# DLRM tower with pairwise bilinear products: the layer outputs of a pair set one slot apart, and four doubles turned by VectorE from a stage

## The chip, the cores and the metric

The kernel runs on one NeuronCore of a Trainium2 chip. Its engines are TensorE (PE), VectorE (DVE), ScalarE (ACT), GpSimd (POOL) and SyncE (SP), which here only issues transfers. The metric is the device time of one execution in microseconds, as the median of the runs.

## The reference, cut to what matters

```python
# ids: 2048 x 32, one table of 64-wide rows for each of the 32 fields
e = jnp.stack([tbl_f[ids[:, f]] for f in range(32)], axis=1)      # 2048 x 32 x 64
rows, cols = np.triu_indices(32, k=1)                             # 496 pairs
p, q = e[:, rows, :], e[:, cols, :]
pij = jnp.einsum('bpe,dpe,bpd->bp', p, kernel, q)                 # one 64 x 64 bilinear form a pair
z = pij @ W.T + b                                                 # 496 -> 256
h = jnp.concatenate([z, dense_ctx], axis=1)                       # 272
h = jnp.maximum(h @ W_top1 + b_top1, 0.0)                         # 512
h = jnp.maximum(h @ W_top2 + b_top2, 0.0)                         # 256
y = h @ W_top3                                                    # 2048 x 1
```

All of it is float32.

## The kernel before

The batch of 2048 is cut into four **chunks** of 512 rows (four tiles of 128). The 32 fields go in 16 **doubles** of two fields, so one double is 128 wide. GpSimd gathers the embeddings of a double with 8 indirect transfers (line 506), 128 batch rows on partitions. All products want the transposed form `emb_t[:, j, :]`: 128 embedding values of the double on partitions, 512 batch columns.

There are two ways to `emb_t` in chunks 1 to 3.

- **Squares**, for doubles 0 to 2 and 7 to 15: SP writes the double to DRAM (`move`, line 457) and reads it back in four transfers so that 32 x 32 squares lie in their final places (line 462), into the same SBUF buffer `emb`. VectorE then turns each square in one instruction (`turn_squares`, line 694).
- **Turns**, for the batched doubles 3 to 6 (`BATCH_DOUBLES`), whose untransposed rows in `emb_first` are needed as well: TensorE transposes two doubles in eight 128 x 128 pieces into one entry of the PSUM ring (line 764), and ScalarE copies 1024 columns out to `emb_t` (line 550).

The work of a chunk is made of 92 **slots** and 32 **batches**. A slot (L794) is a group of matmuls of one double `m` against the operands of another double `j`, into one entry (two banks) of the PSUM ring `bilinear`; VectorE multiplies it by `emb_t[:, j]` into `prod` (L672; the four slots a chunk within doubles take four half instructions, L669). A batch (L808) is the same for one tile of 128 rows against all four batched doubles at once; VectorE multiplies it (L683), and ScalarE reduces it (L601). Every two slots, TensorE sums four blocks of `prod` over partitions (**sum**, L835). A `join` (L819) at the chunk's end turns the reduced batches in.

The dense layers of chunk i run inside chunk i + 1: seven **layer outputs** (L878), of four matmuls each but the last with two. Outputs come in pairs 0 and 1, 2 and 3, 4 and 5, each pair in one ring entry, and 6 alone.

The order of all this is one list, `PROGRAM`, built by `program()`; each engine walks it and takes its own kinds of steps. Tables say behind which slot a step comes:

```python
TURNS_EARLY = {90: 3}                      # turn of doubles 3, 4 of the next chunk
TURNS = {6: 5}                             # turn of doubles 5, 6 of this chunk
SQUARES_EARLY = {80: 0, 82: 1, 84: 2}
SQUARES = {8: 7, 16: 8, 21: 9, 25: 10, 29: 11, 34: 12, 38: 13, 50: 14, 58: 15}
LAYERS = (10, 21, 25, 38)                  # pairs of outputs of the chunk before
```

The PSUM ring has three entries (`RING`), used in turn by slots, batches, turns and layer outputs. A use starts on TensorE only when the use three before it has been read out (`ring_free`): by VectorE for slots and batches, by ScalarE for turns and outputs. The first slot or batch of a row `m` waits in `row_ready` until double `m` and all below it are in `emb_t`. SP's queue is in order: all moves of chunk i + 1, double by double, then the output of chunk i.

Of the kernel before, what the change touches and what calls it, by code (L numbers as in the profile page):

```python
# [15 lines left out]
P = 128  # L16
# [76 lines left out]
TURNS_EARLY = {90: 3}  # L93
TURNS = {6: 5}
# [128 lines left out]
def program():  # L223
# [4 lines left out]
    for at, (kind, i, which) in enumerate(ALL_UNITS):  # L228
# [8 lines left out]
        if kind == "slot":  # L237
# [8 lines left out]
            if i + 1 < NCHUNKS and which in TURNS_EARLY:  # L246
                steps.append(("turn", i + 1, (TURNS_EARLY[which], 2)))
            if i > 0 and which in TURNS:
                steps.append(("turn", i, (TURNS[which], 2)))
            if i > 0 and which in LAYERS:  # L250
                first = 2 * LAYERS.index(which)
                steps += [("layer", i - 1, k) for k in range(first, min(first + 2, NOUTS))]
# [28 lines left out]
SQUARES_USE = {step[1:]: n for n, step in enumerate(step for step in PROGRAM if step[0] == "squares")}  # L281
BATCH_USE = {step[1:]: n for n, step in enumerate(step for step in PROGRAM if step[0] == "batch")}
# [8 lines left out]
def by_squares(i, j):  # L291

    return j >= FIRST_SQUARE if i == 0 else j not in BATCH_DOUBLES
# [7 lines left out]
def build(nc, moved, tables, ids, looked_ids, dense_t, k_slots, w_cols, l0_b, w_top1, b_top1, w_top2, b_top2, w_top3, out):  # L301
# [6 lines left out]
    with ExitStack() as ctx:  # L308
# [15 lines left out]
        batch_sums = sb("batch_sums", [P, 4, HALVES, P])  # L324
        ids_sb = sb("ids_sb", [P, BATCH // P, NUM_FIELDS], i32)
# [51 lines left out]
        s_moved = [sem(f"s_moved{j}") for j in OTHER_DOUBLES]  # L377
        s_squares = sem("s_squares")
# [53 lines left out]
        def _(sp):  # L432
# [20 lines left out]
            def move(i, j):  # L453

                at = OTHER_DOUBLES.index(j)
                sp.wait_ge(*gathered(i, j))
                sp.dma_start(moved[at].rearrange("(t p) d -> p t d", p=P),
                             emb[:, at, :, :, :].rearrange("p t f e -> p t (f e)")).then_inc(s_written, 16)
                sp.wait_ge(s_written, 16 * next(writes))
                to = emb[:, at, :, :, :].rearrange("p t f e -> p (t f e)").rearrange("p (b d) -> p b d", d=SQUARE)  # L460
                for n in range(0, P, SQUARE):
                    sp.dma_start(to[n:n + SQUARE],  # L462
                                 moved[at].rearrange("(b p) d -> p b d", p=SQUARE)[:, :, n:n + SQUARE]
                                 ).then_inc(s_moved[at], 16)
# [488 lines left out]
```

## Time and profile before

| | |
|---|---|
| median of 3 runs | 774.14 us (773.98 to 776.79) |
| the profiled execution | 775.19 us |
| its span, first to last instruction | 773.4 us |
| busy: TensorE, VectorE, ScalarE, GpSimd | 739.6, 642.8, 531.6, 472.7 us |
| share of the chain that ended last: TensorE, GpSimd, issue, VectorE | 63%, 14%, 11%, 10% |
| granted TensorE clock, mean | 0.991 |

The profile is of one execution. The span leaves out what lies before the first and behind the last instruction, so it is a little shorter than the execution's own time. A timeline row gives the start of a group of like instructions, then its length until the last one's end; since instructions overlap, the distance between the starts of two rows says better what one costs than its length. What stands in square brackets is idle time of that engine just before the row, and who ended it.

### The profile page before, as it was taken

The numbers are of one execution on the slowest core, as the hardware profiler recorded it, in microseconds if no ns is written. First come the engines' busy times: TensorE is split into PE (matmuls) and PEld (weight loads), VectorE is DVE, ScalarE is ACT, GpSimd is POOL, SyncE is SP. The second block draws the span as 40 slices with busy tenths as digits, with TensorE's granted clock in tenths as the row PEclk, the third lists the DMA queues.
The fourth block names the chain that finished last, engine by engine and source line by source line (L and its number), as shares of the span: only waits on it lengthen the run. The fifth ranks groups of instructions, "written<-read, shape, count | busy, mean of one in ns | idle before, by whom it ended". The sixth has DMA issues, their size and how long they took to land.

```text
span 773.4 us, 28990 instructions
## 1 busy us (share of the span) xinstructions
PE 739.6 (96%) x11356; PEld 259.1 (34%) x11356; DVE 642.8 (83%) x619; ACT 531.6 (69%) x4156; POOL 472.7 (61%) x502
## 2 busy tenths in 40 slices
PE   4998779999999999999999999999999999999998
PEld 1332213333234332333233332333333332333333
DVE  4586769999977769999995769999995859999960
ACT  0101768999944669999922669998941669999952
POOL 6777777777777777777777777777777730000000
PEclk9999988999999999999999999999999999999999
DMA  7931234343124334441144333421344430000000
GB/s 206 394 94 29 55 82 84 76 82 65 29 44 81 75 78 84 83 84 29 30 82 85 80 78 78 82 43 28 59 81 85 82 70 4 3 2 3 3 4 0
DMA packets 133562, 52.91 MB, mean 68 GB/s; under 512 B 100329, under 2 KB 123113, under 8 KB 132913
## 3 DMA queue, kind: packets, MB, share of 16 engines
q1 hardware_dynamic: 115256, 32.00, 17.8%
q0 software_dynamic: 15872, 16.28, 10.7%
q10 hardware_dynamic: 2296, 2.77, 1.2%
q8 instruction: 89, 1.46, 0.8%
q14 instruction: 49, 0.39, 0.2%
HBM read 39.73 MB, written 11.28 MB: 66 GB/s over the span
## 4 chain that ended last, share of the span: by engine, by line
PE 63%; POOL 14%; issue 11%; DVE 10%; DMA 2%; ACT 0%; SPq 0%; DVEq 0%; POOLq 0%
PE bilinear L794 28%; PE sums L835 14%; PE bilinear L808 11%; PE bilinear L878 10%; POOL emb_first L506 7%; POOL emb L506 7%; DVE prod L672 5%; DVE batch_prod L683 2%; DVE prod L669 2%; DVE emb_t L694 1%; DMA moved<-emb 1%; DMA emb<-table,ids_sb 1%; DMA emb<-moved 1%; PE sums L819 0%; SPq L462 0%
## 5 line engine op out<-in xcount | busy, mean ns | idle before, releaser
L601 ACT ACTIVATE batch_prod<-batch_prod 128x64 f32<-128x64 f32 x2048 | 489.6, 244 | 44.2 <-DVE batch_prod L683 44.0
L672 DVE TENSOR_TENSOR prod<-bilinear,emb_t 128x1024 f32<-128x1024 f32 x352 | 415.3, 1213 | 63.4 <-PE bilinear L794 55.2
L506 POOL DMA_INDIRECT emb<-table,ids_sb x368 | 348.9, 948 | 116.0 <-issue 108.0
L601 ACT ACTIVATION_READ_ACCUMULATOR batch_prod<-batch_prod 128x1 f32 x2048 | 389.6, 190 | 0.0
L794 PE MATMUL bilinear<-emb_t,k_sb 64*32 64x512 f32 x5888 | 373.5, 596 | 15.6 <-DVE emb_t L694 5.3
L835 PE MATMUL sums<-prod,row_sel 64*32 64x512 f32 x2944 | 197.7, 592 | 2.3 <-DVE prod L672 1.8
L794 PEld LDWEIGHTS bilinear<-emb_t,k_sb 64*32 64x32 f32 x5888 | 105.7, 106 | 232.2 <-issue 139.9
L683 DVE TENSOR_TENSOR batch_prod<-bilinear,emb_first 128x1024 f32<-128x1024 f32 x128 | 155.0, 1211 | 4.3 <-PE bilinear L808 4.0
L506 POOL DMA_INDIRECT emb_first<-table,ids_sb x128 | 123.1, 962 | 38.9 <-issue 37.1
L808 PE MATMUL bilinear<-k_sb,emb_t 64*32 64x512 f32 x2048 | 138.6, 596 | 0.5 <-DVE prod L669 0.5
L835 PEld LDWEIGHTS sums<-prod,row_sel 64*32 64x32 f32 x2944 | 57.7, 108 | 105.8 <-issue 95.0
L808 PEld LDWEIGHTS bilinear<-k_sb,emb_t 64*32 64x32 f32 x2048 | 38.8, 107 | 74.2 <-issue 41.9
L878 PE MATMUL bilinear<-sums_sb,w_comb_sb 128*128 128x512 f32 x128 | 56.7, 597 | 0.0
L582 ACT ACTIVATE h_sb<-bilinear,b_comb_sb 128x512 f32<-128x512 f32 x16 | 11.0, 687 | 61.2 <-PE bilinear L878 61.2
L550 ACT ACTIVATE emb_t<-bilinear 128x512 f32<-128x512 f32 (+1 forms) x15 | 11.5, 766 | 54.5 <-PE bilinear L764 49.5
L669 DVE TENSOR_TENSOR prod<-bilinear,emb_t 64x512 f32<-64x512 f32 x64 | 44.1, 689 | 1.9 <-PE bilinear L794 0.7
L694 DVE STREAM_TRANSPOSE emb_t<-emb 128x512 f32<-128x512 f32 x43 | 30.1, 701 | 15.9 <-DMA emb<-moved 15.8
L878 PEld LDWEIGHTS bilinear<-sums_sb,w_comb_sb 128*128 128x128 f32 x128 | 23.7, 190 | 32.3 <-issue 29.5
L561 ACT ACTIVATE sums_sb<-sums 128x512 f32<-128x512 f32 x16 | 8.7, 595 | 32.1 <-PE sums L819 24.5
L878 PE MATMUL bilinear<-h_sb,w_sb 128*128 128x512 f32 x64 | 28.4, 597 | 0.0
L719 PE MATMUL bilinear<-prod,batch_prod 125*32 125x512 f32 x128 | 17.5, 662 | 10.1 <-DVE prod L638 10.0
L586 ACT ACTIVATE sums_sb<-bilinear,b_sb 128x512 f32<-128x512 f32 x8 | 5.5, 687 | 26.5 <-PE bilinear L878 26.5
(34 smaller groups left out, 90.0 us busy)
## 6 DMA issues: line engine op xcount, KB each, us to landing
moved<-emb SPq DMA_DIRECT2D x43, 256.0 KB
emb<-moved SPq DMA_DIRECT2D x172, 64.0 KB
emb<-table,ids_sb POOLq DMA_INDIRECT x368
emb_first<-table,ids_sb POOLq DMA_INDIRECT x128
k_sb<-k_slots SPq DMA_DIRECT2D x2, 896.0 KB, 13.7
k_sb<-k_slots SPq DMA_DIRECT2D x1, 1600.0 KB, 17.6
k_sb<-k_slots SPq DMA_DIRECT2D x1, 1408.0 KB, 13.8
k_sb<-k_slots SPq DMA_DIRECT2D x1, 1088.0 KB, 10.3
```

The lines of the kernel that those rows point to most:

```text
L506: nc.gpsimd.indirect_dma_start(fields_of(i, j, t)[:, f % 2, :], None, tables[f], bass.IndirectOffsetOnAxis(ap=ids_sb[:, start + t, f:f + 1 ...
L550: nc.scalar.activation(emb_t[:, j:j + several, 0:n], bilinear[:, bank:bank + several, 0:n], ACT.Copy).then_inc(s_emb_t, 1)
L601: last = nc.scalar.activation(products, products, ACT.Copy, accum_out=batch_sums[:, t, half, row + f:row + f + 1])
L669: last = nc.vector.tensor_tensor(prod[rows, at + half, 0:n], bilinear[rows, bank + half, 0:n], emb_t[by, double, 0:n], ALU.mult)
L672: last = nc.vector.tensor_tensor(prod[:, at:at + 2, 0:n], bilinear[:, bank:bank + 2, 0:n], emb_t[:, j:j + 1, 0:n].to_broadcast([P, 2, n]), ...
L683: nc.vector.tensor_tensor(batch_prod[:, use % BATCH_PRODS, :, :], bilinear[:, bank:bank + 2, :], first.to_broadcast([P, 2, COLS]), ALU.mul ...
L694: nc.vector.transpose(emb_t[:, j, :], emb[:, at, :, :, :].rearrange("p t f e -> p (t f e)")).then_inc(s_squares, 1)
L719: last = nc.tensor.matmul(bilinear[col:col + QUARTER, bank, :], tables_sb[0:TABLE_PARTS, f, k, e:e + QUARTER], one_hot[0:TABLE_PARTS, n % ...
L794: last = nc.tensor.matmul(bilinear[col:col + QUARTER, bank + row // EMB, 0:n], k_sb[row:row + EMB, operand, col:col + QUARTER], emb_t[row: ...
L808: last = nc.tensor.matmul(bilinear[col:col + QUARTER, bank + row // EMB, :], emb_t[row:row + EMB, m, t * P + col:t * P + col + QUARTER], k ...
L835: last = nc.tensor.matmul(sums[32 * b:32 * b + 32, half, 0:n], row_sel[rows, 31 - pos:63 - pos], prod[rows, at + b, 0:n], start=pos == 0, ...
L878: last = nc.tensor.matmul(layer_bank(i, k)[0:weights.shape[1], 0:n], weights, x, start=term == 0, stop=term == LAYER_TERMS[k] - 1)
```

## The change

Two things are changed.

The second output of each pair comes one slot later than the first: outputs 0 and 1 behind slots 10 and 11, 2 and 3 behind 21 and 22, 4 and 5 behind 25 and 26. Both still lie in the ring entry that the first one takes.

The batched doubles 3 to 6 of chunks 1 to 3 no longer go by TensorE and ScalarE. SP moves them through DRAM as it moves the others, but reads them back into a new buffer `stage` of one double, because `emb_first` must stay as it was gathered. VectorE turns the squares out of `stage`. As there is one stage, the read of a batched double waits until the square turn of the one before has ended. The squares of doubles 3, 4, 5 and 6 come behind slots 85 and 89 of the chunk before and behind slots 3 and 7; that of double 7 goes from slot 8 to slot 10. SP's queue stays in order of doubles.

```diff
-TURNS_EARLY = {90: 3}
-TURNS = {6: 5}
-SQUARES_EARLY = {80: 0, 82: 1, 84: 2}
-SQUARES = {8: 7, 16: 8, 21: 9, 25: 10, 29: 11, 34: 12, 38: 13, 50: 14, 58: 15}
-LAYERS = (10, 21, 25, 38)
+SQUARES_EARLY = {80: 0, 82: 1, 84: 2, 85: 3, 89: 4}
+SQUARES = {3: 5, 7: 6, 10: 7, 16: 8, 21: 9, 25: 10, 29: 11, 34: 12, 38: 13, 50: 14, 58: 15}
+LAYERS = {10: 0, 11: 1, 21: 2, 22: 3, 25: 4, 26: 5, 38: 6}
...
+STAGED = [use for use in SQUARES_USE if use[1] in BATCH_DOUBLES]
...
 def by_squares(i, j):
-    return j >= FIRST_SQUARE if i == 0 else j not in BATCH_DOUBLES
+    return i > 0 or j >= FIRST_SQUARE
...
+        stage = sb("stage", [P, COLS])
...
             def move(i, j):
-                at = OTHER_DOUBLES.index(j)
                 sp.wait_ge(*gathered(i, j))
-                sp.dma_start(moved[at].rearrange("(t p) d -> p t d", p=P),
-                             emb[:, at, :, :, :].rearrange("p t f e -> p t (f e)")).then_inc(s_written, 16)
+                sp.dma_start(moved[j].rearrange("(t p) d -> p t d", p=P),
+                             fields_of(i, j, slice(None)).rearrange("p t f e -> p t (f e)")).then_inc(s_written, 16)
                 sp.wait_ge(s_written, 16 * next(writes))
-                to = emb[:, at, :, :, :].rearrange("p t f e -> p (t f e)").rearrange("p (b d) -> p b d", d=SQUARE)
+                if j in BATCH_DOUBLES:
+                    to, landed = stage[:], s_staged
+                    if STAGED.index((i, j)) > 0:
+                        sp.wait_ge(s_squares, SQUARES_USE[STAGED[STAGED.index((i, j)) - 1]] + 1)
+                else:
+                    at = OTHER_DOUBLES.index(j)
+                    to, landed = emb[:, at, :, :, :].rearrange("p t f e -> p (t f e)"), s_moved[at]
+                to = to.rearrange("p (b d) -> p b d", d=SQUARE)
                 for n in range(0, P, SQUARE):
...
-                    for j in OTHER_DOUBLES:
+                    for j in range(DOUBLES):
                         move(i + 1, j)
...
             def turn_squares(i, j):
-                at = OTHER_DOUBLES.index(j)
-                dve.wait_ge(s_moved[at], 16 * (P // SQUARE) * (i + by_squares(0, j)))
+                if j in BATCH_DOUBLES:
+                    dve.wait_ge(s_staged, 16 * (P // SQUARE) * (STAGED.index((i, j)) + 1))
+                    source = stage[:]
...
-                        pe.wait_ge(s_squares, max(SQUARES_USE[i, d] for d in OTHER_DOUBLES if d <= m) + 1)
-                        if m >= BATCH_DOUBLES[0]:
-                            pe.wait_ge(s_emb_t, max(TURN_OF[i, d] for d in BATCH_DOUBLES if d <= m) + 1)
+                        pe.wait_ge(s_squares, max(SQUARES_USE[i, d] for d in range(m + 1)) + 1)
```

TensorE from slot 5 of chunk 3 to slot 12 (slot matmuls write `bilinear` from `emb_t`, sums write `sums`; x8 is one slot or one sum). Before:

```order
L794 MATMUL bilinear<-emb_t,k_sb 32x512 x8
L835 MATMUL sums<-prod,row_sel 32x512 x8
L794 MATMUL bilinear<-emb_t,k_sb 32x512 x8
L764 MATMUL bilinear<-ident,emb_first 128x128 x8
L794 MATMUL bilinear<-emb_t,k_sb 32x512 x8
L835 MATMUL sums<-prod,row_sel 32x512 x8
L794 MATMUL bilinear<-emb_t,k_sb 32x512 x16
L835 MATMUL sums<-prod,row_sel 32x512 x8
L794 MATMUL bilinear<-emb_t,k_sb 32x512 x8
L878 MATMUL bilinear<-sums_sb,w_comb_sb 128x512 x8
L794 MATMUL bilinear<-emb_t,k_sb 32x512 x8
L835 MATMUL sums<-prod,row_sel 32x512 x8
```

And in the change, the same slots:

```order
L798 MATMUL bilinear<-emb_t,k_sb 32x512 x8
L839 MATMUL sums<-prod,row_sel 32x512 x8
L798 MATMUL bilinear<-emb_t,k_sb 32x512 x16
L839 MATMUL sums<-prod,row_sel 32x512 x8
L798 MATMUL bilinear<-emb_t,k_sb 32x512 x16
L839 MATMUL sums<-prod,row_sel 32x512 x8
L798 MATMUL bilinear<-emb_t,k_sb 32x512 x8
L882 MATMUL bilinear<-sums_sb,w_comb_sb 128x512 x4
L798 MATMUL bilinear<-emb_t,k_sb 32x512 x8
L882 MATMUL bilinear<-sums_sb,w_comb_sb 128x512 x4
L839 MATMUL sums<-prod,row_sel 32x512 x8
L798 MATMUL bilinear<-emb_t,k_sb 32x512 x8
```

The turn is gone, and one slot stands between the two outputs (x4 each).

VectorE at the end of chunk 2, from square 2 behind slot 84 to slots 86 to 89, slot 90 (64x512 x4) and the first slots of chunk 3. Before:

```order
L694 STREAM_TRANSPOSE emb_t<-emb 128x512
L683 TENSOR_TENSOR batch_prod<-bilinear,emb_first 128x1024
L672 TENSOR_TENSOR prod<-bilinear,emb_t 128x1024 x5
L669 TENSOR_TENSOR prod<-bilinear,emb_t 64x512 x4
L672 TENSOR_TENSOR prod<-bilinear,emb_t 128x1024 x5
L669 TENSOR_TENSOR prod<-bilinear,emb_t 64x512 x4
L672 TENSOR_TENSOR prod<-bilinear,emb_t 128x1024 x4
L694 STREAM_TRANSPOSE emb_t<-emb 128x512
```

And in the change:

```order
L701 STREAM_TRANSPOSE emb_t<-emb 128x512
L685 TENSOR_TENSOR batch_prod<-bilinear,emb_first 128x1024
L674 TENSOR_TENSOR prod<-bilinear,emb_t 128x1024
L701 STREAM_TRANSPOSE emb_t<-stage 128x512
L674 TENSOR_TENSOR prod<-bilinear,emb_t 128x1024 x4
L701 STREAM_TRANSPOSE emb_t<-stage 128x512
L671 TENSOR_TENSOR prod<-bilinear,emb_t 64x512 x4
L674 TENSOR_TENSOR prod<-bilinear,emb_t 128x1024 x5
L701 STREAM_TRANSPOSE emb_t<-stage 128x512
L671 TENSOR_TENSOR prod<-bilinear,emb_t 64x512 x4
L674 TENSOR_TENSOR prod<-bilinear,emb_t 128x1024 x3
L701 STREAM_TRANSPOSE emb_t<-stage 128x512
```

Four square turns have come in, behind slots 85, 89, 3 and 7, all from the stage.

SP in the change, moves of doubles 4 to 7 of chunk 3 (a move is one write, then a read in four transfers):

```order
L452 DMA moved<-emb_first 128x4x128 [waits s_gathered_first1_4]
L464 DMA stage<-moved 32x16x32 [waits s_squares,s_written]
L464 DMA stage<-moved 32x16x32 x3
L452 DMA moved<-emb_first 128x4x128 [waits s_gathered_first1_5]
L464 DMA stage<-moved 32x16x32 [waits s_squares,s_written]
L464 DMA stage<-moved 32x16x32 x3
L452 DMA moved<-emb_first 128x4x128 [waits s_gathered_first1_6]
L464 DMA stage<-moved 32x16x32 [waits s_squares,s_written]
L464 DMA stage<-moved 32x16x32 x3
L452 DMA moved<-emb 128x4x128 [waits s_gathered7]
L464 DMA emb<-moved 32x16x32 [waits s_written]
```

The reads into the stage now wait for a square turn (`s_squares`), and double 7 stands behind them; before, doubles 4 to 6 were not in this queue and no read waited for VectorE.

## Rows read from the trace of the kernel before

**Rows 1.** One chunk: us; busy PE, PEld, DVE, ACT, POOL (instructions); clock, DMA share, GB/s
```profile
408.80:586.40 177.60, 176.24 (x2803) 61.70 (x2797) 156.25 (x149) 131.66 (x1037) 134.29 (x143) 1.00 0.35 70
```

**Rows 2.** TensorE in order of time: start us, us, engine, line, operation
```profile
565.15 1.07 PE L794 MATMUL bilinear<-emb_t,k_sb 64*32 64x512 f32 x16
566.15 1.09 PE L764 MATMUL bilinear<-ident,emb_first 128*128 128x128 f32 x8
...
568.05 1.06 PE L835 MATMUL sums<-prod,row_sel 64*32 64x512 f32 x16
569.72 1.95 PE L794 MATMUL bilinear<-emb_t,k_sb 64*32 64x512 f32 x32 [0.60 <-DVE prod L669]
...
585.38 1.06 PE L794 MATMUL bilinear<-emb_t,k_sb 64*32 64x512 f32 x16
586.38 7.13 PE L878 MATMUL bilinear<-sums_sb,w_comb_sb 128*128 128x512 f32 x16
593.44 1.09 PE L794 MATMUL bilinear<-emb_t,k_sb 64*32 64x512 f32 x16
594.32 1.06 PE L835 MATMUL sums<-prod,row_sel 64*32 64x512 f32 x16
...
646.60 1.06 PE L835 MATMUL sums<-prod,row_sel 64*32 64x512 f32 x16
...
650.04 1.06 PE L835 MATMUL sums<-prod,row_sel 64*32 64x512 f32 x16
```

**Rows 3.** VectorE in order of time, the same stretch
```profile
559.29 0.69 DVE L694 STREAM_TRANSPOSE emb_t<-emb 128x512 f32<-128x512 f32 x1
559.91 1.18 DVE L683 TENSOR_TENSOR batch_prod<-bilinear,emb_first 128x1024 f32<-128x1024 f32 x1
561.02 5.73 DVE L672 TENSOR_TENSOR prod<-bilinear,emb_t 128x1024 f32<-128x1024 f32 x5
566.78 2.80 DVE L669 TENSOR_TENSOR prod<-bilinear,emb_t 64x512 f32<-64x512 f32 x4
569.61 1.23 DVE L672 TENSOR_TENSOR prod<-bilinear,emb_t 128x1024 f32<-128x1024 f32 x1
571.19 2.36 DVE L672 TENSOR_TENSOR prod<-bilinear,emb_t 128x1024 f32<-128x1024 f32 x2 [0.35 <-PE bilinear L794]
573.70 2.36 DVE L672 TENSOR_TENSOR prod<-bilinear,emb_t 128x1024 f32<-128x1024 f32 x2 [0.16 <-PE bilinear L794]
576.22 2.80 DVE L669 TENSOR_TENSOR prod<-bilinear,emb_t 64x512 f32<-64x512 f32 x4 [0.16 <-PE bilinear L794]
...
580.43 1.23 DVE L672 TENSOR_TENSOR prod<-bilinear,emb_t 128x1024 f32<-128x1024 f32 x1 [0.16 <-PE bilinear L794]
582.46 1.23 DVE L672 TENSOR_TENSOR prod<-bilinear,emb_t 128x1024 f32<-128x1024 f32 x1 [0.80 <-PE bilinear L794]
584.19 1.23 DVE L672 TENSOR_TENSOR prod<-bilinear,emb_t 128x1024 f32<-128x1024 f32 x1 [0.51 <-PE bilinear L794]
...
594.71 1.23 DVE L672 TENSOR_TENSOR prod<-bilinear,emb_t 128x1024 f32<-128x1024 f32 x1 [6.43 <-PE bilinear L794]
596.42 1.23 DVE L672 TENSOR_TENSOR prod<-bilinear,emb_t 128x1024 f32<-128x1024 f32 x1 [0.49 <-PE bilinear L794]
...
645.53 2.34 DVE L672 TENSOR_TENSOR prod<-bilinear,emb_t 128x1024 f32<-128x1024 f32 x2
647.79 1.21 DVE L683 TENSOR_TENSOR batch_prod<-bilinear,emb_first 128x1024 f32<-128x1024 f32 x1
```

**Rows 4.** SP's queue in order of time, moves of double 7, chunks 1 and 3
```profile
229.44 0.38 SPq L457 DMA_DIRECT2D moved<-emb  x1
232.21 1.90 SPq L462 DMA_DIRECT2D emb<-moved  x4
...
552.45 3.32 SPq L462 DMA_DIRECT2D emb<-moved  x4
```

**Rows 5.** VectorE where chunk 1 turns double 7
```profile
236.05 0.71 DVE L694 STREAM_TRANSPOSE emb_t<-emb 128x512 f32<-128x512 f32 x1 [6.41 <-DMA emb<-moved]
```

More of the change, by code:

```diff
@@ L245, in program @@
                 steps.append(("squares", i + 1, SQUARES_EARLY[which]))
[L246 to L249, printed above, removed]
             if i > 0 and which in LAYERS:
-                first = 2 * LAYERS.index(which)
-                steps += [("layer", i - 1, k) for k in range(first, min(first + 2, NOUTS))]
+                steps.append(("layer", i - 1, LAYERS[which]))
         else:
@@ L377, in build @@
         s_moved = [sem(f"s_moved{j}") for j in OTHER_DOUBLES]
+        s_staged = sem("s_staged")
         s_squares = sem("s_squares")
@@ L686, in turn_squares @@
             def turn_squares(i, j):
-                at = OTHER_DOUBLES.index(j)
-                dve.wait_ge(s_moved[at], 16 * (P // SQUARE) * (i + by_squares(0, j)))
+                if j in BATCH_DOUBLES:
+                    dve.wait_ge(s_staged, 16 * (P // SQUARE) * (STAGED.index((i, j)) + 1))
+                    source = stage[:]
+                else:
+                    at = OTHER_DOUBLES.index(j)
+                    dve.wait_ge(s_moved[at], 16 * (P // SQUARE) * (i + by_squares(0, j)))
+                    source = emb[:, at, :, :, :].rearrange("p t f e -> p (t f e)")
                 if i > 0:
@@ L693, in turn_squares @@
                     dve.wait_ge(s_batch_prod, BATCH_USE[i - 1, (j, CHUNKS[i - 1][1] - 1)] + 1)
-                nc.vector.transpose(emb_t[:, j, :], emb[:, at, :, :, :].rearrange("p t f e -> p (t f e)")
-                                    ).then_inc(s_squares, 1)
+                nc.vector.transpose(emb_t[:, j, :], source).then_inc(s_squares, 1)
             for kind, i, which in PROGRAM:
@@ L948 @@
     out = nc.dram_tensor("out", (1, BATCH), mybir.dt.float32, kind="ExternalOutput").ap()
-    moved = nc.dram_tensor("moved", (len(OTHER_DOUBLES), COLS, P), mybir.dt.float32, kind="Internal").ap()
+    moved = nc.dram_tensor("moved", (DOUBLES, COLS, P), mybir.dt.float32, kind="Internal").ap()
     build(nc, moved, tables, ids, looked_ids, dense_t, k_slots, w_cols, l0_b, w_top1, b_top1, w_top2, b_top2, w_top3, out)
```

4 lines of the change are left out of this document (2 added, 2 removed).

## The prediction

> **What bounds the kernel now.** I read each engine's busy time in one chunk, then both engines in order of time where the change cuts in, then SP's queue. In one whole chunk of 177.6 us, taken from layer 0 to layer 0, TensorE has 176.2 us of work and VectorE 156.3 [rows 1]. So TensorE looks like the bound, with 21 us to spare on VectorE.
>
> That average hides two regimes. A slot or a batch costs VectorE 1.13 us from start to start (two slots from 645.53 to 647.79 take 2.26 [rows 3]). On TensorE two slots, one batch and one sum together take 650.04 - 646.60 = 3.44 us, 0.86 each [rows 2]; VectorE has three of these steps to do, 3.39 us. The two engines are level, and each 0.62 us square turn of VectorE (559.29 to 559.91 [rows 3]) or wider step tips the balance to it. The last slots of a chunk show this: from 559.29 to 570.8 VectorE has no gap at all, and TensorE waits 0.60 us for slot 90 (its row at 569.72 [rows 2]). After that TensorE leads again: VectorE is idle for 0.35, 0.16, 0.16, 0.16, 0.80 and 0.51 us between 570.8 and 585, 2.14 us in all, and for 6.43 us during the first pair of layer outputs [rows 3].
>
> **Part 1: three boundaries lose two turns each on TensorE.** A turn with its switch costs 568.05 - 565.15 = 2.90 us for slot, turn, slot, less two slots of 0.86: 1.18 us [rows 2]. Two of them at three chunk boundaries are 7.08 us of TensorE time. Six evictions leave ScalarE too; nothing on the path waits for it here, so they count as nothing.
>
> **Part 2: VectorE gets four square turns per boundary instead.** 4 x 0.62 = 2.48 us each boundary. What this does depends on which regime they land in. I take the boundary into the last chunk, whose rows stand here; the one before it repeats it, and the first has two batches more in the tail.
>
> Squares 3 (after slot 85) and 4 (after slot 89) land where VectorE has no gap. Slot 90 is then done at 569.61 + 1.24 = 570.85 us. The turn behind slot 90 used up one of the ring's three entries; without it, it is slot 1 of the new chunk, not slot 0, that has to wait for slot 90. It starts at about 570.99, against 569.72 + 0.86 = 570.58 before: TensorE is 0.41 us *later* although its first turn is gone. The first turn buys nothing because VectorE was binding there.
>
> From slot 1 to layer 0 TensorE leads, and here the second turn's 1.18 us comes off. Layer 0 starts at 586.38 + 0.41 - 1.18 = 585.61. Does VectorE keep up? Its ring entry must be free, which means slot 8 multiplied: from 570.85, five slots (5.65), square 5 (0.62), slot 4 (a slot of four pieces, 2.83 as slot 90 from 566.78 to 569.61 [rows 3]), three slots (3.39), square 6 (0.62), slot 8 (1.13) give 585.09. It does, with 0.5 us left: squares 5 and 6 lie in the 2.14 us of idle time and cost nothing. If that idle time were smaller by 0.5 us they would show. Net gain: 0.77 us per boundary, 2.3 us in all.
>
> By the Trainium skill (VectorE: DVE Perf Modes, section "Rules for kernel authors"), a 128x128 transpose belongs on TensorE when PSUM will do as the destination. What the rows say of the price: 1.18 / 2 = 0.59 us of TensorE for a double [rows 2] against 0.62 us of VectorE [rows 3], so neither is cheaper, and the stretch decides. By the rule as it stands the sum would be the last of the rivals below, 783 us.
>
> **Part 3: the second output one slot later.** No work goes, but a layer output is entered and left twice. Entering costs 586.38 - 585.38 - 0.86 = 0.14 us, leaving 594.32 - 593.44 - 0.86 = 0.02 [rows 2]. Three pairs are split in each of three chunks: 9 x 0.16 = 1.4 us lost. The gain would be VectorE's idle time inside a pair: with a slot in the middle it does that slot's 1.13 us during the second output. This only pays if VectorE binds right behind the pair, and it does not: behind the pair it waits again, 0.49 us at 596.42 [rows 3]. Gain taken as nothing.
>
> **Part 4: moves and the stage.** Twelve more moves (12 writes, 48 reads) run on SP's queue. Doubles 3 to 6 now share one stage, so each one's read waits for the square turn of the double before, and everything behind it on SP (double 7 first) waits too. From the first read's issue to VectorE's start takes 236.05 - 232.21 = 3.84 us; the issue of four reads took 1.90 us there and 3.32 us at 552.45, so up to 5.26 us [rows 4, 5]. The tightest place is square 4: between squares 3 and 4 are four slots, 4.52 us. At 3.84 nothing waits; at 5.26 VectorE, which binds there, waits some 0.8 us at two boundaries (the first has two batches more between them), 1.6 us. I take 0, nearer to the usual issue, and keep 1.6 for the range. Square 5 has 2.83 + 5 x 1.13 = 8.5 us, square 6 has 2.83 + 3 x 1.13 = 6.2 us. Double 7: SP leaves stage read 6 some 2 us after square 5, then needs 2.77 us for the write (229.44 to 232.21 [rows 4]) and 3.84 for the read, 8.6 us; square 5 to slot 10 is 2.83 + 6 x 1.13 + 0.62 = 10.2 us. The first user of double 7 on TensorE is a batch behind slot 12, with both outputs in front of it, 9 us later. That also covers chunk 1, where double 7 arrives at 236.05 whatever is done: VectorE's wait of 6.41 us [rows 5] stays hidden behind layers 0 and 1, as now.
>
> **The sum.** -2.3 + 1.4 + 0 = -0.9 us. The profiled execution took 775.19 us (span 773.4), so it would take 774.3; the runs' median is 774.14, 1.05 below it. **Forecast: 773.2 us.** A measurement of this kernel can tell about 0.5%, 3.9 us, from no change.
>
> **Rivals.**
> - *The turns' time comes back in full* (faster). If VectorE's lack of gaps in the tail is only its queue being kept full by TensorE, squares 3 and 4 cost nothing and 7.08 - 1.44 = 5.6 us are gained: 768.5 us. For it: TensorE is busy 176.2 of 177.6 us. Against: TensorE's wait of 0.60 us for slot 90.
> - *The split pays* (faster). Were VectorE the bound behind every pair, each of nine splits would give up to 1.13 us: 10.2 - 1.4 + 2.3 = 11.1, 763.0 us. Against: 0.49 us of idle time behind the pair.
> - *The stage turns round too slowly* (slower). Squares 4, 5 and 6 share one buffer. If a read needs 7.5 us from square to square (more reads on SP, gathers beside them), VectorE stands 3.0 us at square 4 at two boundaries, 0.8 at the first and 1.3 us at each square 6, 10.7 us in all: 784 us. It starts to cost at 4.5 us, and passes 0.5% at about 6.5. Against: the longest that the rows allow is 5.26.
> - *VectorE binds the whole boundary*, the rule's case (slower). All four squares are on the path and neither turn's time is used: 3 x 2.48 + 1.4 = +8.9, 783.0 us. Against: the 2.14 us of idle time.
> - *A part does nothing*: without the split, -2.3 (771.8); both are inside the likeliest case.
>
> **How the numbers follow.** Likeliest case 0.76; turns in full 0.16; split pays 0.02; slow stage 0.04; VectorE binds all 0.02. The likeliest case alone runs from 771.7 (0.5 us more won at each boundary) to 776.0 (1.6 us of stage waits, and a median that sits 1 us higher, as the runs' own do). To hold 8 in 10 the range takes in the edge of the first rival: 768.8 to 776.4. Faster by over 0.5% (below 770.3): 0.16 + 0.02 = 0.18. Slower: 0.06. Same: 0.76.
>
> **What would show it.** TensorE: no transposes after the first chunk; the layer outputs as rows of 8 with one slot between, 1.00 and 0.88 us around each. VectorE: 55 square turns instead of 43, no gap from slot 80 to slot 91, TensorE waiting about 0.8 us for slot 90 at slot 1. Chunk to chunk 177.3 us instead of 177.6. No wait of VectorE for a read into the stage above 0.8 us. The forecast is wrong if VectorE shows gaps in the tail (then the turns count in full), if TensorE waits for square 5 or 6, or if the idle time behind the outputs is gone.

## The result, and the profile after

The change is slower: 779.09 us, the median of 20 runs (775.3 to 783.16), against 774.74 for the kernel before in 20 runs beside them. The ratio is 1.0049, with an interval of 1.0036 to 1.0063, so it lost some 3.8 us (2.8 to 4.9); the two medians lie 4.35 us apart. The forecast was 773.2, and its range ended at 776.4.

The profiled execution took 778.09 us, with a span of 776.0, against 775.19 and 773.4 before. It is 1.0 us under its median, so the profile shows 2.6 of the 3.8 us. Busy: TensorE 736.1, VectorE 648.3 us, so TensorE lost work and VectorE gained some, as planned. 55 square turns are there, 12 of them from the stage.

The same stretch as in [rows 1], layer 0 to layer 0 of the last two chunks, by the view of windows with the same columns:

```profile
408.14:586.10 177.96, 174.90 (x2788) 59.59 (x2781) 158.36 (x153) 129.94 (x1035) 134.70 (x143) 1.00 0.38 76
```

TensorE's work fell by 1.34 us, but the chunk grew from 177.60 to 177.96; 177.3 was forecast. The clock is 1.00 in both, so these 0.36 us are work and waits.

TensorE in order of time through the last boundary (answers to [rows 2]; L798 slots, L839 sums, L882 layers):

```profile
564.37 1.09 PE L798 MATMUL bilinear<-emb_t,k_sb 64*32 64x512 f32 x16 [0.63 <-DVE prod L674]
...
568.68 1.07 PE L798 MATMUL bilinear<-emb_t,k_sb 64*32 64x512 f32 x16
571.48 1.09 PE L798 MATMUL bilinear<-emb_t,k_sb 64*32 64x512 f32 x16 [1.73 <-DVE prod L671]
...
585.10 1.07 PE L798 MATMUL bilinear<-emb_t,k_sb 64*32 64x512 f32 x16
586.10 3.70 PE L882 MATMUL bilinear<-sums_sb,w_comb_sb 128*128 128x512 f32 x8
589.73 1.09 PE L798 MATMUL bilinear<-emb_t,k_sb 64*32 64x512 f32 x16
590.75 3.70 PE L882 MATMUL bilinear<-sums_sb,w_comb_sb 128*128 128x512 f32 x8
594.38 1.09 PE L839 MATMUL sums<-prod,row_sel 64*32 64x512 f32 x16
595.26 1.06 PE L798 MATMUL bilinear<-emb_t,k_sb 64*32 64x512 f32 x16
```

No turn stands in it. Slot 1 waits for slot 90 (1.73 us, with 0.63 a little earlier), nothing waits for squares 5 and 6, and layer 0 starts at 586.10.

The two outputs carry a number that the rows of before did not hold apart. From a single output to the slot behind it are 589.73 - 586.10 = 3.63 us. A pair lasted 593.44 - 586.38 = 7.06 us [rows 2]. With p for an output's own work and x for the way out of it, 2p + x = 7.06 and p + x = 3.63: p = 3.43, x = 0.20. Splitting a pair adds this 0.20, the 0.14 of entering (590.75 - 589.73 - 0.86 = 0.16 here) and 0.02 behind: **0.36 us, not 0.16**. That p is not an assumption of this split: at its end the kernel before has four outputs in a row, 762.37 - 748.63 = 13.74 us (rows further down), 3.43 to 3.44 each.

VectorE over the same stretch (answers to [rows 3]; L701 square turns, L671 the four pieces of slot 90):

```profile
559.65 0.69 DVE L701 STREAM_TRANSPOSE emb_t<-emb 128x512 f32<-128x512 f32 x1
...
562.51 0.69 DVE L701 STREAM_TRANSPOSE emb_t<-stage 128x512 f32<-128x512 f32 x1
563.12 4.58 DVE L674 TENSOR_TENSOR prod<-bilinear,emb_t 128x1024 f32<-128x1024 f32 x4
567.80 0.71 DVE L701 STREAM_TRANSPOSE emb_t<-stage 128x512 f32<-128x512 f32 x1
568.54 2.79 DVE L671 TENSOR_TENSOR prod<-bilinear,emb_t 64x512 f32<-64x512 f32 x4
571.37 5.75 DVE L674 TENSOR_TENSOR prod<-bilinear,emb_t 128x1024 f32<-128x1024 f32 x5
577.03 0.70 DVE L701 STREAM_TRANSPOSE emb_t<-stage 128x512 f32<-128x512 f32 x1
...
591.14 1.23 DVE L674 TENSOR_TENSOR prod<-bilinear,emb_t 128x1024 f32<-128x1024 f32 x1 [2.46 <-PE bilinear L798]
596.51 1.23 DVE L674 TENSOR_TENSOR prod<-bilinear,emb_t 128x1024 f32<-128x1024 f32 x1 [4.14 <-PE bilinear L798]
...
599.08 2.36 DVE L674 TENSOR_TENSOR prod<-bilinear,emb_t 128x1024 f32<-128x1024 f32 x2 [0.22 <-PE bilinear L798]
```

VectorE has no gap from square 2 to the outputs. It stands still 2.46 and 4.14 us around them, where it stood 6.43 before, and is idle again behind them (0.22). So the slot in the middle bought nothing, as forecast.

Only one square in this execution waits for its read, in chunk 2. VectorE, and SP at the same place:

```profile
384.40 0.69 DVE L701 STREAM_TRANSPOSE emb_t<-stage 128x512 f32<-128x512 f32 x1
385.01 4.58 DVE L674 TENSOR_TENSOR prod<-bilinear,emb_t 128x1024 f32<-128x1024 f32 x4
389.84 0.71 DVE L701 STREAM_TRANSPOSE emb_t<-stage 128x512 f32<-128x512 f32 x1 [0.25 <-DMA stage<-moved]
```

```profile
385.17 2.75 SPq L464 DMA_DIRECT2D stage<-moved  x4
```

From where VectorE goes on behind square 3 (385.01) to the start of square 4 the stage took 4.83 us, 4.67 of them from the first read's issue. The sum had 3.84 with 5.26 as its bound.

The last place is one that the prediction did not look at, the end of the kernel. The clock there, by windows:

```profile
749.40:752.90 3.50, 3.50 (x8) 1.83 (x8) 0.00 (x0) 1.08 (x2) 0.00 (x0) 0.56 0.02 5
748.00:778.00 30.00, 25.81 (x76) 10.96 (x60) 0.00 (x0) 5.80 (x9) 0.00 (x0) 0.92 0.00 1
```

And TensorE's rows around it, of the change and then of the kernel before:

```profile
747.60 1.09 PE L839 MATMUL sums<-prod,row_sel 64*32 64x512 f32 x16 [1.79 <-DVE prod L674]
748.62 1.62 PE L823 MATMUL sums<-ident,batch_sums 128*128 128x128 f32 x8
750.04 15.10 PE L882 MATMUL bilinear<-sums_sb,w_comb_sb 128*128 128x512 f32 x32
```

```profile
746.68 1.09 PE L835 MATMUL sums<-prod,row_sel 64*32 64x512 f32 x16 [1.79 <-DVE prod L672]
747.70 1.09 PE L819 MATMUL sums<-ident,batch_sums 128*128 128x128 f32 x8
748.63 13.90 PE L878 MATMUL bilinear<-sums_sb,w_comb_sb 128*128 128x512 f32 x32
762.37 7.03 PE L878 MATMUL bilinear<-h_sb,w_sb 128*128 128x512 f32 x16
```

The granted clock is 0.56 over the first of these windows and 0.50 inside it, from 749.10 to 752.40, which is the lower of its two levels (1.2 and 2.4 GHz), and the same work takes (1.62 - 1.09) + (15.10 - 13.90) = 1.7 us longer. In both executions TensorE had waited 1.79 us just before; only one lost its clock.

**Where the 2.6 us of the profile come from.** Splits +3.2 (9 x 0.36), boundaries about -2.4, this clock stretch +1.7: +2.5. By stretches: layer 0 of chunk 1 starts 0.82 us earlier than before (229.93 against 230.75; two executions of one kernel differ there by up to 1 us), the next two chunks take 0.19 and 0.36 us more (178.21 and 177.96 against 178.02 and 177.60), and from the last layer 0 to the end it is 189.90 against 187.02 us, 2.88 more, 1.08 of it splits and 1.7 the clock. In a whole chunk the boundary wins 0.72 (1.08 - 0.36) and the three splits give 1.08 back.

### The profile page after: what moved, and what is told of

Same layout as the page of the kernel before. It is cut to its first block, busy times and chain, and to the rows that moved or that the text cites. A ratio compares the mean times of both kernels' runs of the same rounds, so it can differ in the third digit from the quotient of the medians.

```text
span 776.0 us, 28971 instructions
## 1 busy us (share of the span) xinstructions
PE 736.1 (95%) x11308; PEld 255.0 (33%) x11308; DVE 648.3 (84%) x631; ACT 526.6 (68%) x4150; POOL 472.0 (61%) x502
## 4 chain that ended last, share of the span: by engine, by line
PE 66%; DVE 12%; POOL 10%; issue 10%; DMA 1%; ACT 0%; SPq 0%; DVEq 0%; POOLq 0%
PE bilinear L798 29%; PE sums L839 15%; PE bilinear L882 11%; PE bilinear L812 11%; DVE prod L674 6%; POOL emb L508 6%; POOL emb_first L508 4%; DVE batch_prod L685 2%; DVE prod L671 2%; DVE emb_t L701 1%; PE sums L823 1%; SPq L464 0%; ACT sums_sb L563 0%; DMA emb<-table,ids_sb 0%; DMA stage<-moved 0%
## 5 line engine op out<-in xcount | busy, mean ns | idle before, releaser
L798 PE MATMUL bilinear<-emb_t,k_sb 64*32 64x512 f32 x5888 | 372.3, 595 | 21.2 <-DVE prod L671 7.3
L839 PE MATMUL sums<-prod,row_sel 64*32 64x512 f32 x2944 | 198.1, 592 | 2.3 <-DVE prod L674 1.8
L798 PEld LDWEIGHTS bilinear<-emb_t,k_sb 64*32 64x32 f32 x5888 | 106.7, 106 | 239.5 <-issue 140.7
L839 PEld LDWEIGHTS sums<-prod,row_sel 64*32 64x32 f32 x2944 | 56.9, 107 | 106.2 <-issue 95.8
L882 PE MATMUL bilinear<-sums_sb,w_comb_sb 128*128 128x512 f32 x128 | 59.5, 612 | 0.0
L671 DVE TENSOR_TENSOR prod<-bilinear,emb_t 64x512 f32<-64x512 f32 x64 | 44.1, 688 | 1.6 <-PE bilinear L798 0.5
L701 DVE STREAM_TRANSPOSE emb_t<-emb 128x512 f32<-128x512 f32 x43 | 30.1, 700 | 14.7 <-DMA emb<-moved 14.6
L552 ACT ACTIVATE emb_t<-bilinear 128x512 f32<-128x512 f32 x9 | 5.4, 596 | 44.7 <-PE bilinear L770 39.7
L882 PEld LDWEIGHTS bilinear<-sums_sb,w_comb_sb 128*128 128x128 f32 x128 | 23.8, 194 | 35.2 <-issue 30.5
L882 PE MATMUL bilinear<-h_sb,w_sb 128*128 128x512 f32 x64 | 29.2, 602 | 0.0
```

What stands on the lines that cost most here:

```text
L671: last = nc.vector.tensor_tensor(prod[rows, at + half, 0:n], bilinear[rows, bank + half, 0:n], emb_t[by, double, 0:n], ALU.mult)
L701: nc.vector.transpose(emb_t[:, j, :], source).then_inc(s_squares, 1)
L798: last = nc.tensor.matmul(bilinear[col:col + QUARTER, bank + row // EMB, 0:n], k_sb[row:row + EMB, operand, col:col + QUARTER], emb_t[row: ...
L839: last = nc.tensor.matmul(sums[32 * b:32 * b + 32, half, 0:n], row_sel[rows, 31 - pos:63 - pos], prod[rows, at + b, 0:n], start=pos == 0, ...
L882: last = nc.tensor.matmul(layer_bank(i, k)[0:weights.shape[1], 0:n], weights, x, start=term == 0, stop=term == LAYER_TERMS[k] - 1)
```

## The experiments

What had to be told apart: the price of a split (0.16 or 0.36 us), the gain at a boundary, and what was left over. For that two explanations stood against each other, the granted clock and the single stage. The expectations, quoted as they were written, name explanations by letters; A and C are the clock, B and S the stage. None of the kernels leaves any of the computation out. Ratios are to runs of the kernel before on the same chip, with their intervals; the **chunk** is the stretch of [rows 1], 177.60 there and 177.96 in the change.

| kernel | stages | outputs | median us, runs | ratio | chunk us | mean clock |
|---|---|---|---|---|---|---|
| before again | - | pairs | 774.63, 11 | 1.000 (0.999 to 1.001) | 177.58 | 0.9917 |
| the change | 1 | split | 779.09, 20 | 1.0049 (1.0036 to 1.0063) | 177.96 | 0.9896 |
| split only | - | split | 783.98, 6 | 1.0105 (1.0086 to 1.0123) | 178.62 | 0.9890 |
| split, square 7 late | - | split | 777.31, 12 | 1.0031 (1.0022 to 1.0040) | 178.54 | 0.9927 |
| squares only | 1 | pairs | 774.64, 12 | 1.000 (0.9988 to 1.0013) | 176.97 | 0.9897 |
| four stages | 4 | split | 775.96, 12 | 1.0016 (1.0006 to 1.0026) | 177.65 | 0.9908 |
| four stages, pairs | 4 | pairs | 772.77, 10 | 0.9967 (0.9953 to 0.9981) | 176.85 | 0.9917 |
| one turn kept | 1 | pairs | 770.99, 6 | 0.995 (0.9934 to 0.9965) | 176.45 | 0.9917 |
| late squares | 4 | pairs | 769.85, 6 | 0.993 (0.9915 to 0.9945) | 175.85 | 0.9923 |
| wide stage | 1 | split | 775.45, 12 | 0.9999 (0.9988 to 1.0011) | 177.61 | 0.9914 |
| tight stage | 1 | split | 783.65, 4 | 1.011 (1.0094 to 1.0127) | 181.16 | 0.9885 |

**The kernel before once more**, no edit, for how time follows clock without the change.

> The kernel before, once more, to see how far its time spreads and at which granted clock. Theory A (part of the loss is lost clock: stretches of TensorE at half speed, which the changed kernel has more of): ratio 1.000, and over its runs a higher time goes with a lower mean clock, about 1.7 us for each 0.0022 of clock (one stretch of 3.41 us at half speed, as the clock row of 748 to 778 us in the changed kernel's trace). Theory B (the spread of the changed kernel, 775.3 to 783.2 us, comes from its reads into the one stage buffer): ratio 1.000, and time and clock have little to do with each other.

Measured: 774.63 us, no difference. Its runs at a mean clock of 0.989, 0.991 and 0.993 lie only about 1 us apart, less than 1.7 us a step: a miss for the plain form of the clock explanation. In the kernel before, the clock is low at 70 to 120 us, around idle times of TensorE of 2.40, 4.28 and 4.99 us, so it likely costs little there. The change's own 20 runs do go with the clock: the five at 0.993 average 776.1 us, the three at 0.985 781.3. These 5.2 us are most of what 0.008 of the clock would be worth if TensorE bound throughout (6.2 us).

**The split alone.** The kernel before with

```diff
-LAYERS = (10, 21, 25, 38)
+LAYERS = {10: 0, 11: 1, 21: 2, 22: 3, 25: 4, 26: 5, 38: 6}
...
```

> Only the second output of each pair is moved one slot back; turns and squares stay as before. My new reading of the change's trace: a single output costs 3.63 us plus 0.14 us to enter, a pair 7.06 plus 0.14, so each of the nine splits costs 0.36 us, not 0.16: +3.2 us, 778.0. The prediction's own term would give +1.4 us. Rival (the split pays, VectorE binds behind a pair): -7 us or more. If the lost clock of the changed kernel comes with the splits, there is some 1.7 us more on top in some runs, at a lower mean clock.

Measured: 783.98 us, 8.1 us above before by the ratio, and slower than the whole change. The chunk grew by 1.02, three splits at 0.34; that was expected, the rest was not. It lies in chunk 1, which takes 183.62 us (232.28 to 415.90) against 178.02, in these rows of TensorE and of VectorE and this window:

```profile
232.28 3.70 PE L877 MATMUL bilinear<-sums_sb,w_comb_sb 128*128 128x512 f32 x8
239.37 1.96 PE L793 MATMUL bilinear<-emb_t,k_sb 64*32 64x512 f32 x16 [3.39 <-DVE prod L671]
```

```profile
237.40 0.71 DVE L693 STREAM_TRANSPOSE emb_t<-emb 128x512 f32<-128x512 f32 x1 [6.22 <-DMA emb<-moved]
```

```profile
239.30:242.70 3.40, 3.33 (x18) 0.99 (x19) 2.15 (x2) 0.00 (x0) 2.49 (x4) 0.55 0.45 106
```

Double 7 reaches VectorE at 237.40, and square 7 stands behind slot 8 there. Slot 11 now lies between the outputs and needs the ring entry of slot 9, which stands behind square 7: TensorE waits 3.39 us, where layer 1 used to cover it. Slot 11 starts 7.09 us after layer 0, against 3.63 in the change, and at the end of the wait the clock falls, to 0.50 from 239.00 to 242.30 (slot and output take 1.89 and 4.15 us instead of 1.02 and 3.63): 3.46 + 1.39 = 4.85 us at this place, and 5.6 - 1.0 = 4.6 over the chunk. So the move of square 7 from slot 8 to slot 10 is no side matter of the change: without it the split is far dearer.

**The split with square 7 late.** The same, and `SQUARES = {10: 7, 16: 8, ...}`.

> The kernel before with split outputs, as the split-only kernel, and square 7 moved from slot 8 to slot 10. In the split-only kernel TensorE waited 3.39 us in chunk 1 for slot 11 to come into the ring, because slot 9 stood behind square 7, whose data arrive at 236 us. If that wait and the 3.4 us stretch at half clock right behind it were all that went beyond the price of a split (0.36 us each, 3.2 us), this kernel takes 778 to 778.5, 5.5 us less than split-only. If splitting costs in another way, it stays near 784.

Measured: 777.31 us, +2.4 (1.7 to 3.1); the chunk grew by 0.94, 0.31 us for each split. By the ratios it is 5.7 us faster than with square 7 behind slot 8. Its profile has no such wait, so that is what the wait with its clock stretch cost, and 4.85 of it was read from rows. The time is a little under what was expected (778 to 778.5), and 3.2 us for the splits lies just above the interval; its mean clock is the highest of all kernels.

**The squares alone**, the change with its outputs in pairs again:

```diff
-LAYERS = {10: 0, 11: 1, 21: 2, 22: 3, 25: 4, 26: 5, 38: 6}
+LAYERS = {10: (0, 1), 21: (2, 3), 25: (4, 5), 38: (6,)}
...
```

> Only doubles 3 to 6 by way of the stage and VectorE; the outputs stay in pairs. Prediction's term: -0.77 us at each of three boundaries, -2.3 us, 772.4. If the single stage buffer holds VectorE up in runs that the one profile does not show: +1 to +2 us and a wide spread. If the square turns bring the lost clock: about -0.6 us, at a mean clock 0.002 below that of before.

Measured: 774.64 us, no difference from before, though its chunk is 0.63 us shorter. The split thus costs 0.0049 of the time, 3.8 us (give or take 1.4, as both ratios have their intervals), and some 2 us of the boundaries' gain are missing. The profile has one wait of 0.24 us for the stage, and a stretch of low clock at the end of the kernel like the change's, with the same 15.10 us for the last four outputs of the first layer: in this one execution it takes back most of three boundaries' 0.63.

**Four stages.** The change with a buffer for each of doubles 3 to 6 (three in `h1_sb`, free at that time), so that no read waits for the square of the double before:

```diff
+        stages = [h1_sb[:, 1, :], h1_sb[:, 2, :], h1_sb[:, 3, :], stage[:]]
...
-                    to, landed = stage[:], s_staged
-                    if STAGED.index((i, j)) > 0:
-                        sp.wait_ge(s_squares, SQUARES_USE[STAGED[STAGED.index((i, j)) - 1]] + 1)
+                    at = BATCH_DOUBLES.index(j)
+                    to, landed = stages[at], s_staged[at]
...
```

> The whole change, but each of doubles 3 to 6 has a buffer of its own (three of them in h1_sb, which is free between output 5 and the next chunk's output 0), so no read waits for a square turn and double 7 does not wait behind them on SP. If the stage's turnaround were the loss: 3 us less than the changed kernel, and a narrow spread. If splits and lost clock are the loss: as the changed kernel, +3 to +4.5 us against before, with the same spread.

Measured: 775.96 us, 1.0016, against 1.0049 with one stage: 2.6 us less (give or take 1.3). In its profile the clock is 0.72 from 214 to 220, behind this wait for slot 90 at slot 1:

```profile
213.49 1.09 PE L804 MATMUL bilinear<-emb_t,k_sb 64*32 64x512 f32 x16 [2.09 <-DVE prod L676]
```

**Four stages and pairs**, both edits. This is the boundary term of the prediction by itself.

> Doubles 3 to 6 by VectorE from four buffers, outputs in pairs. Against the squares-only kernel (one stage, 774.6 us) it takes away the wait of a read for the square turn before it. Theory S (the shared stage costs time in many runs, as changed kernel against four stages showed, 3 us): 1 to 3 us below squares-only, 772 to 773.5, near the predicted -2.3. Theory C (only lost clock ate the gain): as squares-only, 774.6. Against the four-stage kernel with split outputs (775.96) it is 9 splits of 0.36 us less: 772.7.

Measured: 772.77 us, 0.9967, which is -2.55 us (-3.6 to -1.5). The chunk is 0.75 shorter. Against the kernel before it, it shows the split again (0.0049, 3.8 us), though by the chunks (177.65 and 176.85) a split costs only 0.27 us; against squares only, the single stage again (0.0033, 2.6 us, give or take 1.5).

**One turn kept.** Pairs, doubles 3 and 4 turned by TensorE behind slot 90 as before, only 5 and 6 by squares from one stage:

```diff
-SQUARES_EARLY = {80: 0, 82: 1, 84: 2, 85: 3, 89: 4}
+TURNED = (3, 4)
+TURNS_EARLY = {90: 3}
+SQUARES_EARLY = {80: 0, 82: 1, 84: 2}
...
```

> Doubles 3 and 4 are turned by TensorE behind slot 90 as before; only 5 and 6 go by the stage. Outputs in pairs. If the first turn bought nothing because VectorE binds in the tail: layer 0 of each chunk starts 1.18 us sooner than before (0.77 in the squares-only kernel), 3.5 us in all, 771.3. Rival (TensorE binds in the tail too, the turn costs its 1.18 us there): 1.2 us a boundary slower than squares-only, 778.

Measured: 770.99 us, about the 771.3 expected. The chunk is 1.15 us shorter than before, one turn's 1.18. At its last boundary TensorE has the turn and a wait of 0.60 us, as before the change:

```profile
562.49 1.09 PE L775 MATMUL bilinear<-ident,emb_first 128*128 128x128 f32 x8
...
566.06 1.95 PE L805 MATMUL bilinear<-emb_t,k_sb 64*32 64x512 f32 x32 [0.60 <-DVE prod L676]
```

Dropping the first turn for two squares ahead of slot 90 is a loss of 0.40 us a boundary (176.45 against 176.85 with four stages, 176.97 with one). Part 2 of the prediction has this loss as 570.99 - 570.58 = 0.41.

**Late squares.** Four stages, pairs, and no square ahead of slot 90 beyond double 2:

```diff
-SQUARES_EARLY = {80: 0, 82: 1, 84: 2, 85: 3, 89: 4}
-SQUARES = {3: 5, 7: 6, 10: 7, 16: 8, ...
+SQUARES_EARLY = {80: 0, 82: 1, 84: 2, 91: 3}
+SQUARES = {3: 4, 7: 5, 9: 6, 10: 7, 16: 8, ...
```

> Four buffers, pairs, and squares 3 to 6 moved out of the tail in which VectorE has no gap: behind slots 91, 3, 7 and 9. If it was their place that cost: slot 90 is done as early as before, slot 1 of the new chunk starts 0.83 us sooner than before, and with the second turn gone layer 0 comes 1.8 us sooner at each of three boundaries, 5.3 us in all, 769.5. If the place does not matter: as four stages with pairs.

Measured: 769.85 us, 0.993, the fastest kernel here, 5.4 us faster than before by the ratio; 769.5 was expected. The chunk is 1.75 shorter. TensorE at the last boundary:

```profile
565.96 1.09 PE L804 MATMUL bilinear<-emb_t,k_sb 64*32 64x512 f32 x16 [0.93 <-DVE prod L676]
...
568.94 1.09 PE L804 MATMUL bilinear<-emb_t,k_sb 64*32 64x512 f32 x16 [0.17 <-DVE prod L679]
...
581.09 7.13 PE L888 MATMUL bilinear<-sums_sb,w_comb_sb 128*128 128x512 f32 x16
```

The wait for slot 90 is 0.93 instead of 1.73 us. Four stages with pairs differs from this kernel in the places of the squares alone: with squares 3 and 4 ahead of slot 90 the chunk is 1.00 us longer, and the whole 2.9 us (0.9967 against 0.993).

**Wide stage.** The change with one stage and split outputs, squares 4 to 7 behind slots 91, 5, 10 and 11.

> The whole change with its one stage, but the stage's squares are further apart: 3, 4, 5, 6, 7 behind slots 85, 91, 5, 10, 11, so that a read has 8.5 us between two squares at the first two and 5.7 at the third, where the change has 4.5, 8.5 and 6.2. If the loss of one stage against four (3 us) is VectorE's wait at square 4, this comes out like the four-stage kernel, 776.0. If it is something else that one stage brings (double 7 and all behind it late on SP, say), it stays at 779.

Measured: 775.45 us, 3.9 us less than the change by the ratios, with no wait for the stage in its profile. It does not separate the explanations, because it also takes square 4 from ahead of slot 90: its chunk is 0.35 shorter than the change's, and its mean clock is 0.0018 higher.

**Tight stage.** The change with square 4 behind slot 87 instead of 89, so that two slots stand between squares 3 and 4.

> The whole change with square 4 behind slot 87 instead of 89: the read into the stage then has two slots, 2.26 us, between squares 3 and 4 at the last two boundaries (three, 3.4 us, at the first). With a turnaround of 3.84 to 5.3 us VectorE must show a wait for stage<-moved of 1.6 to 3 us at each, and up to 1.9 at the first: 3.6 to 7.9 us above the kernel with the wide stage (775.45), 779 to 783. If the shared stage costs by another way than this wait, it stays at the 779.1 of the change.

Measured: 783.65 us, +8.5 by the ratio. The waits are of the expected size, and the time lies a little above the expected 779 to 783. VectorE waits 1.82, 2.81 and 3.03 us for the stage at the three boundaries; the middle one, then TensorE and the clock there:

```profile
386.86 0.69 DVE L701 STREAM_TRANSPOSE emb_t<-stage 128x512 f32<-128x512 f32 x1
387.47 2.31 DVE L674 TENSOR_TENSOR prod<-bilinear,emb_t 128x1024 f32<-128x1024 f32 x2
392.59 0.71 DVE L701 STREAM_TRANSPOSE emb_t<-stage 128x512 f32<-128x512 f32 x1 [2.81 <-DMA stage<-moved]
```

```profile
394.47 1.67 PE L798 MATMUL bilinear<-emb_t,k_sb 64*32 64x512 f32 x16 [2.95 <-DVE prod L674]
```

```profile
395.30:398.70 3.40, 3.40 (x40) 1.01 (x32) 3.30 (x6) 0.00 (x0) 2.67 (x3) 0.56 0.70 153
```

From behind square 3 to the start of square 4 it takes 5.12 us here (387.47 to 392.59), and 5.27 and 5.35 at the other two boundaries, so a turnaround above the 4.52 us of four slots is common. The issue of the four reads took 3.23 us here, but 1.90 and 1.94 in the two longer ones: what grew there is the time from the last issue to VectorE's start, 3.2 us. And at TensorE's waits of 2.95 and 3.17 us the clock fell, to 0.50 from 394.90 to 398.20 and from 575.80 to 579.10.

**The change, two more executions**, no edit.

> The changed kernel itself, to see another execution of it in the trace. Theory S: where its time is above 777 us, VectorE shows a wait for stage<-moved at square 4 or 6, of 0.5 to 2 us. Theory C: no such wait, and the time above 775.5 is stretches at half clock, 1.7 us each.

> As the look before: either waits for stage<-moved of 0.5 to 2 us (theory S) or only lost clock (theory C).

Measured: 777.73 and 777.07 us. The waits for the stage add up to 0.27 us in the first and 0.77 in the second; the second's only one, VectorE and the SP queue:

```profile
568.94 0.71 DVE L701 STREAM_TRANSPOSE emb_t<-stage 128x512 f32<-128x512 f32 x1 [0.77 <-DMA stage<-moved]
```

```profile
563.74 2.25 SPq L464 DMA_DIRECT2D stage<-moved  x4
```

A turnaround of 5.3 us, by which the stage would wait at two boundaries of every execution, is not the rule: over three executions six such places show 0, 0, 0, 0.25, 0.27 and 0.77 us. So the expectation by the stage, 0.5 to 2 us, came true in the second only. The first has the low clock from 748.2, the second has none in the end part. Their chunks are 178.05 and 178.73 us, against 177.96 in the change's first profile.

## Why the prediction was wrong

**What held.** VectorE binds in the tail, so the first turn bought nothing. That is shown: with that turn kept the chunk is shorter by 1.15, nearly the second turn's whole 1.18, without it by 0.75. Squares 5 and 6 cost nothing: TensorE waits for neither. The boundary term was forecast at -2.3 us and is -2.55 (-3.6 to -1.5) where it stands alone. The slot between the outputs gains nothing. Square 7 and its double arrive in time.

**First failed step: the price of a split (part 3).** It read the way out of an output only in the slot behind the pair (593.44 to 594.32), and called the remainder, 0.02 us, the whole of leaving. The pair's 7.06 us already held one exit of 0.20, and 7.06 / 2 = 3.53 passed for an output's work. The rows of before held the answer at their end, 3.43 to 3.44 for each of four outputs in a row. The term is 9 x 0.36 = 3.2 us instead of 1.4. By chunks a split measures 0.31 and 0.34 (178.54 and 178.62 against 177.60) and 0.33 and 0.27 (177.96 against 176.97, 177.65 against 176.85); in whole times the nine are 2.4 us on the kernel before and 3.8 on the change. Why the last is more than nine times the chunks' price is not shown. This alone turns -0.9 into +0.9 and would have left the forecast at 775.0, inside its range.

**Second: the stage (part 4).** The turnaround was taken at 3.84 us, "nearer to the usual issue". Where it can be seen, at the seven places where VectorE waits for square 4, it is 4.66 to 5.20 us from the first read's issue, near the bound of 5.26, and 4.8 to 5.35 with the 0.15 us that SP takes to issue, which the comparison with four slots left out. At three of six places in the change it was short enough for no wait. The bound let only the issue grow. The time from the last issue to VectorE's start, 1.94 us in [rows 4, 5], grew as well, to 3.25. What VectorE waits directly is 0 to 0.8 us an execution, so the 1.6 kept for the range was enough for the waits. But one stage instead of four costs 2.6 us, twice (with splits and with pairs). Of these, 0.1 to 0.3 us a chunk show between the profiles of the runs, and up to 1.1 with the change's second further execution. The granted clock, 0.9896 against 0.9908 and 0.9897 against 0.9917, makes 0.9 and 1.6 us more, if all of the loss lies where TensorE binds. The rest is not settled.

**Third: a term that the sum lacked, TensorE's clock.** The prediction asked of TensorE only when slot 1 starts. That was right: square 2 to slot 1 was forecast at 570.99 - 559.29 = 11.70 us and took 571.48 - 559.65 = 11.83. The wait in front of it was said to be about 0.8 us, which its own rows do not give: without the turn, slot 0 would end at 568.05 - 1.18 + 2 x 0.86 = 568.59, 2.4 us ahead of 570.99. Measured are 1.73 with 0.63 ahead of it (2.09 and 1.89 at slot 1 of the other boundaries, against 0.60 to 0.99 before). For the start of slot 1 this is the same thing, since the missing turn had only become idle time. For the clock it may not be. In the later chunks the clock fell at each of the three longest waits of TensorE (2.95, 3.17 and 3.39 us) and behind one of 2.09, while other waits between 1.5 and 2.4 us left it alone, the 2.09 of the change among them. At the end of the kernel all 14 profiles have the same wait of 1.8 us; the clock falls behind it in four (the change, the first of its two further executions, squares only, four stages with pairs). All four are among the seven that have squares 3 and 4 ahead of slot 90, with waits of 1.5 us and more at every boundary; in the seven others it never does. That the longer idle times cause it is the likely reading, but no run changed them alone, and the mean clock of four stages with pairs, 0.9917, is no lower than that of the kernel before. If TensorE bound throughout, the change's lower mean clock would be worth (0.9913 - 0.9896) x 775 = 1.3 us, an upper estimate that overlaps with the clock's share of the stage's 2.6.

**The sum redone:** -2.5 for the boundaries, +3.2 to 3.8 for the splits, +2.6 for the single stage with its clock: +3.3 to +3.9, against +3.8 (2.8 to 4.9) measured. The upper end, with 3.8 for the splits, must come out, as its three terms are the differences between the same kernels; the independent sum is the one with 3.2, which is priced from rows.

**The rivals.** The turns in full, and VectorE binding the whole boundary, both fall by the chunk lengths (177.96; with the true price of the splits they wanted 177.60 + 1.08 - 2.36 = 176.3 and 177.60 + 1.08 + 2.48 = 181.2). The slow stage was right in its direction, and was priced by waits that do not occur in the change; moved by two slots it does occur and costs 4.7 us more (1.0110 against 1.0049). By the Trainium skill (VectorE: DVE Perf Modes, "Rules for kernel authors") the transposes belong on TensorE. In this kernel the engine is not what decides, at 0.59 and 0.62 us a double either way: keeping one turn on TensorE beats squares 3 and 4 ahead of slot 90, and squares placed later do at least as well as the turn (chunk 175.85 against 176.45; the whole times, 0.993 and 0.995, are not apart beyond their intervals).

**The range** was too narrow for sizes that were off to the same side: the splits by 1.8 us, and the single stage with its clock by 2.6, of which the range kept 1.6 for waits alone. Another 0.6 us is the base: the forecast stood on a median of 774.14, and the same kernel took 774.74 beside the change.

## To carry to other kernels

When a block of k like instructions is cut in two, do not halve its length: it holds one way in and one way out, and the cut adds both whole. Look for a place where such blocks stand in a row, because the distance between their starts is one block without an exit. Here the end of the kernel before had one, 13.74 us for four outputs. The seventh output, which already stood alone, would have misled: it is one column wide, and of its 1.81 us (654.17 to 655.98) two matmuls at 3.43 / 4 leave 0.1 us for the exit, not 0.20.

Work that is moved from a bound engine into a stretch where the other engine binds turns into idle time of the first; placed behind that stretch, a few slots later, the same four squares made the kernel 2.9 us faster (0.9967 to 0.993). The rest of the way from the change's +3.8 to -5.4 us is the pairs and the four stages. A read that must wait for a buffer's last use should get at least the longest turnaround that the rows show as its distance, and not the usual one.

## What the runs showed of the hardware

- **Going in and out of a full-array matmul.** Between slots (64x32 tiles) and layer outputs (128x128) TensorE loses 0.14 to 0.16 us on the way in and 0.20 + 0.02 on the way out. The Trainium skill (TensorEngine Tiling (Array Packing), "Key Properties") says that a change of the tiling mode drains TensorE. The trace agrees in so far as each change takes this time; what TensorE does in it is not shown.
- **The clock behind a wait.** Around the end of TensorE's waits of 2.95, 3.17 and 3.39 us the granted clock was 0.50, 1.2 instead of 2.4 GHz, over windows of 3.3 us, three times in three. One such stretch cost 1.4 to 1.7 us where TensorE bound. Behind shorter waits it mostly stayed at 1.00, but fell once behind one of 2.09 us, and behind the last one of 1.8 us in four executions of 14.
- **A read back through DRAM.** From the last use of the buffer to the turn of the new data, four reads of 64 KB took 4.8 to 5.35 us where VectorE waited for them: 0.15 us until SP issues, 1.9 to 3.2 for the four issues, and 1.7 to 3.25 from the last issue to VectorE's start (in the second further execution of the change 5.20 - 2.25 = 2.95). The Trainium skill (DMA: Bandwidth & Descriptors, "Anatomy of one DMA") gives a fixed part of about 2.0 us for one transfer issued by GpSimd. These reads from SP took from 0.3 us less to 1.25 us more than that behind their last issue, and for the stage the measured number decides.
